# Four small sums per token: from VectorE to GpSimd and ScalarE, in a four-layer Mamba tower

**Profiler page.** One profiled execution on the slowest core, in us unless ns is written; L12 is line 12 of the kernel. 1 busy time (PEld: TensorE's weight loads), 2 busy tenths in 40 slices (PEclk: granted clock), 3 DMA queues, 4 the chain that ended last, 5 costly groups with the idle time before them and its releaser, 6 DMA issues.

```text
span 858.9 us, 13009 instructions
## 1 busy us (share of the span) xinstructions
PE 737.6 (86%) x3887; PEld 338.4 (39%) x3887; DVE 709.2 (83%) x1158; ACT 536.8 (62%) x985; POOL 569.1 (66%) x732
## 2 busy tenths in 40 slices
PE   7676768999998999989999999899899898898782
PEld 4444413334334344353343343433533434223361
DVE  5477718989989889889799898898897988987687
ACT  0374585867868877777677778677777876113231
POOL 0274883885987968868869778599688785312233
PEclk9985769999999999999999999999999999899996
DMA  8100593883965847848739468668395594686011
GB/s 289 56 26 13 121 222 95 198 222 82 222 178 130 210 107 176 216 122 207 210 82 216 114 163 217 169 145 228 94 211 142 118 234 119 139 225 148 7 38 56
DMA packets 59785, 128.06 MB, mean 149 GB/s; under 512 B 9812, under 2 KB 15236, under 8 KB 59204
## 3 DMA queue, kind: packets, MB, share of 16 engines
q1 hardware_dynamic: 59716, 127.23, 58.8%
HBM read 74.48 MB, written 52.72 MB: 148 GB/s over the span
## 4 chain that ended last, share of the span: by engine, by line
PE 27%; POOL 26%; DVE 21%; ACT 10%; issue 8%; SPq 5%; DMA 2%; POOLq 0%; DVEq 0%; ACTq 0%
POOL pads L633 13%; POOL xi L633 4%; POOL late L648 4%; DVE late L1331 4%; PE dense_ps L911 3%; PE readout L949 3%; PE decay L963 3%; PE dense_ps L1007 3%; ACT prods L766 2%; SPq L519 2%; PE sums L988 2%; PE dense_ps L901 2%; DVE xs L1242 2%; PE dense_ps L927 2%; ACT pads L758 1%
## 5 line engine op out<-in xcount | busy, mean ns | idle before, releaser
L766 ACT ACTIVATE prods<-pads,par_sb 128x384 f32<-128x384 f32 x276 | 156.6, 608 | 25.0 <-POOL xi L633 16.6
L901 PE MATMUL dense_ps<-xT,win_sb 128*128 128x384 f32 x384 | 151.2, 521 | 20.2 <-ACT gate_sb L739 10.5
L633 POOL TENSOR_TENSOR pads<-pads,prods 128x384 f32<-128x384 f32 x138 | 149.4, 1083 | 28.6 <-ACT prods L766 15.5
L633 POOL TENSOR_TENSOR xi<-xi,prods 128x384 f32<-128x384 f32 x138 | 138.1, 1011 | 13.9 <-ACT prods L766 0.5
L1335 DVE TENSOR_TENSOR late<-inject,late 128x1024 f32<-128x1024 f32 x88 | 107.8, 1225 | 9.2
L974 PE MATMUL inject<-late,lu 28*64 28x512 f32 x768 | 111.0, 649 | 1.6 <-DVE late L1335 0.5
L1331 DVE SCALAR_TENSOR_TENSOR late<-decay,late 128x1024 f32<-128x1024 f32 x88 | 106.8, 1214 | 5.0 <-PE decay L963 4.6
L901 PEld LDWEIGHTS dense_ps<-xT,win_sb 128*128 128x128 f32 x384 | 67.7, 194 | 102.7 <-DVE xs L1289 23.7
L949 PE MATMUL readout<-late,lq 128*48 128x512 f32 x384 | 106.5, 630 | 0.8 <-DVE late L1321 0.7
L963 PE MATMUL decay<-late,cst_sb 24*64 24x512 f32 x704 | 100.2, 640 | 7.0 <-DVE late L1331 4.9
L648 POOL TENSOR_TENSOR late<-gate_sb,late 128x512 f32<-128x512 f32 x36 | 63.9, 1774 | 57.7 <-ACT late L814 57.6
(11 more groups left out here) (165 smaller groups left out, 1370.2 us busy)
## 6 DMA issues: line engine op xcount, KB each, us to landing
xd<-xs SPq DMA_DIRECT2D x48, 448.0 KB, 6.6
late<-xd SPq DMA_DIRECT2D x96, 224.0 KB
xd<-xs SPq DMA_DIRECT2D x48, 384.0 KB, 6.1
late<-xd SPq DMA_DIRECT2D x88, 192.0 KB
yd<-xs SPq DMA_DIRECT2D x48, 192.0 KB, 4.8
late<-yd SPq DMA_DIRECT2D x72, 128.0 KB, 4.2
late<-xd SPq DMA_DIRECT2D x88, 96.0 KB
win_sb<-w_in SPq DMA_DIRECT2D x4, 1024.0 KB, 7.2
```

The costliest lines, as they stand in the source:

```text
L633: nc.gpsimd.tensor_tensor(acc, acc, by_time(prods[:, m % CRING, :]), ALU.add).then_inc(added, 1)
L766: nc.scalar.activation(prods[:, m % CRING, :], pads[:, v, c, SEQS * k:SEQS * k + UT], ACT.Copy, scale=par_sb[:, l % 2, w + k:w + k + 1]).t ...
L901: mm = nc.tensor.matmul(dense_ps[:, b, 0:UT], win_sb[:, k, o:o + P], xT[:, k, UT * i:UT * i + UT], start=(k == 0), stop=(k == KH - 1))
```

**Timings so far.**

| | before |
|---|---|
| median of 3 runs | 857.87 us |
| the profiled execution | 860.68 us, span 858.9 us |
| PE (TensorE) busy | 737.6 us, 86% |
| DVE (VectorE) busy | 709.2 us, 83% |
| ACT (ScalarE) busy | 536.8 us, 62% |
| POOL (GpSimd) busy | 569.1 us, 66% |
| chain that ended last, by engine | PE 27%, POOL 26%, DVE 21%, ACT 10%, issue 8%, DMA queue 5% |

**Task.**

```python
proj = jnp.einsum('bsd,pd->bsp', x_inner, x_proj_w[l])
dt_raw, Bm, Cm = (proj[..., :1], proj[..., 1:1 + N], proj[..., 1 + N:])     # N = 16
dt = jax.nn.softplus(dt_raw * dt_proj_w[l][:, 0] + dt_proj_b[l])
def step(h, inp_t):
    dt_t, x_t, B_t, C_t = inp_t
    h = h + dt_t[..., None] * (h * A + x_t[..., None] * B_t[:, None, :])
    return h, jnp.einsum('bdn,bn->bd', h, C_t)
y = scan(step) + x_inner * D[l]
y = layernorm(y) * sigmoid(res)
x = res_x + jnp.einsum('bsd,hd->bsh', y, out_proj_w[l])
```

**Modification.** The three products of B and C per unit are made by GpSimd. ScalarE then goes over each of the four rows of 16 with a copy that scales by `Y_SCALE` and adds up into `cb`; the separate reduction and scaling on VectorE are gone. `cb` keeps its place in the common list. `cb_step` now counts four per unit instead of five.

```diff
+                elif kind == "cb":            # GpSimd
+                    _, l, i = item
+                    u = unit(l, i)
+                    bm, cm = pr[:, :, 1:1 + N], pr[:, :, 1 + N:XP]
+                    moved(pool, ("projn", l, i))
+                    if u:
+                        pool.wait_ge(cb_step, 4 * u)
+                    else:
+                        pool.wait_ge(cst_step, 9)
+                    nc.gpsimd.tensor_tensor(cbt[:, 2], cm[:, 1], bm[:, 0], ALU.mult).then_inc(cb_made, 1)
+                    nc.gpsimd.tensor_tensor(cbt[:, 0:2], cm[:, 0:2], bm[:, 0:2], ALU.mult).then_inc(cb_made, 1)
+                    pool.wait_ge(cb_made, 3 * u + 1)
+                    nc.gpsimd.tensor_tensor(cbt[:, 3], cbt[:, 2], powers[:, 2], ALU.mult).then_inc(cb_made, 1)
...
                 elif kind == "projn":         # ScalarE
-                        act.wait_ge(cb_step, 5 * u)
+                        act.wait_ge(cb_made, 3 * u)
...
+                elif kind == "cb":
+                    u = unit(*item[1:])
+                    act.wait_ge(cb_made, 3 * (u + 1))
+                    if u:
+                        act.wait_ge(i_step, 4 * u)
+                    for k in range(4):
+                        nc.scalar.activation(cbt[:, k], cbt[:, k], ACT.Copy, scale=Y_SCALE,
+                                             accum_out=cb[:, k:k + 1]).then_inc(cb_step, 1)
...
-                elif kind == "cb":            # VectorE
-                    _, l, i = item
-                    u = unit(l, i)
-                    bm, cm = pr[:, :, 1:1 + N], pr[:, :, 1 + N:XP]
-                    moved(dve, ("projn", l, i))
-                    nc.vector.tensor_tensor(cbt[:, 0:2], cm[:, 0:2], bm[:, 0:2], ALU.mult).then_inc(cb_step, 1)
-                    nc.vector.tensor_tensor(cbt[:, 2], cm[:, 1], bm[:, 0], ALU.mult).then_inc(cb_step, 1)
-                    dve.wait_ge(cb_step, 5 * u + 2)
-                    nc.vector.tensor_tensor(cbt[:, 3], cbt[:, 2], powers[:, 2], ALU.mult).then_inc(cb_step, 1)
-                    dve.wait_ge(cb_step, 5 * u + 3)
-                    nc.vector.tensor_reduce(cb[:], cbt[:], AX.X, ALU.add).then_inc(cb_step, 1)
-                    dve.wait_ge(cb_step, 5 * u + 4)
-                    nc.vector.tensor_scalar(cb[:], cb[:], Y_SCALE, None, ALU.mult).then_inc(cb_step, 1)
...
                 elif kind == "iadd":
-                    dve.wait_ge(cb_step, 5 * (u + 1))
+                    dve.wait_ge(cb_step, 4 * (u + 1))
```

More of the change, by code:

```diff
@@ L379, in build @@
         lq_zeroed, picked_done = sem("lq_zeroed"), sem("picked_done")
+        cb_made = sem("cb_made")
         z_done, sp_done, dt_done, v_done, pa_made, pb_made, cb_step, i_step = (
```

**After the run.** The edit cost 0.85% of the run time.

The changed kernel takes 866.64 us (median of 8 runs, 864.21 to 869.44) against 859.36 us for the kernel before (8 runs, 855.0 to 863.61): ratio 1.0085, 95% interval 1.0055 to 1.0116. It is slower by just under one per cent.

The account below looks back on a forecast made before the run. The prediction took the chain through PE, VectorE, PE's matmuls and ScalarE's first drain of the next unit as the bound; 0.7 to 1.3 us a unit made 857.9 + 10 = 868 us, predicted as 867, range 854 to 877.

Parts of the forecast that it names:

- GpSimd's three products: After the gate on GpSimd: about 0.3 us each; as a later rival, they put off the reciprocal deviations by 0.7 us.
- The direction and the size: Whole kernel: 8 to 15 us slower over 11 or 12 units, 867 us; chance of over 1% slower 0.55.
- the base: Time of the kernel before, 857.9 us, to which the forecast added 10 us.
- the delay on ScalarE: From `sexp` and `sln` on, every later ScalarE item comes 1.9 to 2.5 us later in a unit.
- VectorE's saving: Five small instructions before the scan step, 1.84 us, 12 times, 22 us; can't pay back the loss at the drain.
- The wait for GpSimd: Ahead of ScalarE's table load: ScalarE waits from 314.38 until about 315.1 us for the products, 0.7 us.
- a copy with its accumulator read: Four on ScalarE after the wait for GpSimd: 0.3 to 0.45 us each, 1.2 to 1.8 us in all.
- The room on ScalarE: Idle time ahead of the normalisation at 322.80: takes up 1.23 us, leaving 0.7 to 1.3 us at the drain.

**Why the prediction was right in its time, and where its sum was off.**

**What caused the measured loss.** The change delays ScalarE by 1.12 us per unit ahead of the table load for the exponential, and ScalarE's fixed order hands this on: exponential, normalised tile, logarithm, copy of the transposed tile `xT` out of PSUM, then TensorE's matmuls on `picked` (the projection's B columns, laid out by VectorE), which wait for that copy, and from there the drain: ScalarE's first copy for the next unit (`pads<-dense_ps`). In a unit at full clock the matmuls started 10.09 us after the projection's copy-out before and 10.62 us after, and the drain came at 15.99 and 16.62 us. With the same four copies moved behind these items the kernel took 858.2 us against 857.9 before; where the change has them it took 866.6 us. Adding four such copies to the kernel before, with VectorE and GpSimd as they were, gave 863.1 us. GpSimd's three products are no rival: in the kernel with the copies moved they stood where the change has them.

**The direction and the size** (predicted 867 us, of a delay of 8 to 15 us over the units): right, 866.6 us. The forecast added 9 to 10 us to 857.9; measured are 7.3 us on 859.4, so the base, which came out 1.5 us higher over eight runs than over three, helped. The close number is in part luck: the delay on ScalarE was put too high, room for it was counted that does not help, and VectorE's saving was put at nothing, and these errors cancelled in part.

**The delay on ScalarE** (predicted 1.9 to 2.5 us a unit): 1.12 us. Two terms were too large. The wait for GpSimd was put at 0.7 us, but shows only 0.22 us of idle time (2.8 us over ten units). And a copy with its accumulator read was put at 0.3 to 0.45 us; the two instructions (0.20 and 0.19 us) overlap, so four pairs take 0.9 us with their gap.

**The room on ScalarE** (predicted: 1.23 us of idle time ahead of a later normalisation takes up that much): this step was wrong. TensorE's wait for the copy of `xT` comes ahead of that idle time, so nothing on TensorE's path is taken up there: in the ninth unit the idle time ahead of the normalisation went from 0.93 us to none, and the drain was late all the same. There the matmuls on `picked` start 9.50 us after the projection when VectorE's work is left out; with the table load 0.79 us late (four copies added to the kernel before), 1.12 us (the change) or 1.92 us (the change with eight copies) they start at 10.29, 10.62 and 11.42 us. In this unit, at full clock up to these matmuls, the delay is passed on one for one. An idle gap counts as slack only if nothing ahead of it, on the delayed engine, feeds the chain.

**VectorE's saving** (predicted: it can't pay anything back): half right. In the kernel before, VectorE's path reached the same matmul at 10.09 us, 0.59 us behind ScalarE's 9.50. Removing the work lets the start move up to ScalarE's path and no further. From projection to drain that is 15.49 instead of 15.99 us, 0.5 us a unit at full clock, and the whole kernel without the work of eleven units took 854.6 us against 857.9, though VectorE was busy 14.8 us less. What is left of the change is 1.12 - 0.59 = 0.53 us at the matmul and 0.63 us at the drain (16.62 against 15.99).

**TensorE's clock** (not in the sum). In the stretch from projection to drain, the units with some half clock (1.2 instead of 2.4 GHz) were 5 of 10 before and 7 of 10 after, in one profile each. There are two places for it. One is the start of the stretch, in five units before and six after. The other is around the matmuls on `picked` and behind them: no unit of ten before, two after (the second and the tenth), nine with the copies doubled. In three of the four units where both kernels had it, the loss was 0.1 us or less, as both took 16.5 to 16.8 us; the fourth, the second unit of the kernel, took 15.0 before and 16.8 after. Of the 6.9 us that the ten stretches lost together, only 1.3 us lie in the two units at full clock in both, and 4.0 us in the second and tenth unit, where the changed kernel had more half clock. One unit of the changed kernel took 18.20 us, with 2.32 us for matmuls that otherwise take 1.56. With the copies doubled eight of ten units were slowed in this way (18.9 to 19.6 us), and the kernel took 883.7 us. Ahead of these matmuls TensorE had waited for ScalarE 1.45 and then 1.35 us in that unit, and 2.23 and 1.35 us in the ninth with the copies doubled, with one group of four matmuls (0.63 us) between; in the kernel before, the ninth unit shows 1.01 and 1.10 us, for VectorE. The same two waits as in the slowed unit stand in three other units of the changed kernel (1.44 to 1.45 and 1.35 us) without a fall, so they were not enough by themselves. The Trainium skill, "TensorE: Matmul & The Clock Gate", section "What's actually happening", says that half rate is the default state and that activity releases it; the runs agree in so far as the fall came in each of the eight units with 2.23 us or more and in one of four with some 1.45 us. The mean granted clock over the runs also goes with the time: 0.9455 with VectorE's work left out (854.6 us), 0.943 before, 0.942 with the copies moved (858.2 us), 0.940 with four copies added to the kernel before (863.1 us), 0.935 with the change, 0.926 with the copies doubled. An estimate: within 30 executions of the kernel before, 0.01 less clock went with some 4.5 us more, so the 0.008 between before and change would go with some 3.5 of the 7.3 us. But a delay that leaves TensorE idle can itself lower the clock, and how much of the loss is clock and how much the delay itself was not separated.

**Left open.** The kernel with the sums moved later has the same stretch as the one without the work (15.50 and 15.49 us), yet it takes 858.2 us and not 854.6. The profiles can't say where the 3.6 us lie: the two executions that were profiled took 855.07 and 855.55 us, so they don't show the difference. The time from the first projection to the second is 59.3 us in one and 55.8 us in the other, but it varies with the kernels in a way that was not followed up. Nor was it followed up why GpSimd's share of the chain rose from 26% to 36%.

**What to carry to other kernels.**

Before work is moved from one engine to another, find the item where their two paths meet and the distance between them: the gain is capped by it (0.59 us here, of 1.9 us removed), while the receiving engine pays from its first item that feeds the meeting point. Put small work behind that item, not ahead of it; the same four copies a few places later cost 8 us less (858.2 against 866.6). When a delay leaves TensorE idle longer, look at the granted clock of the next matmuls too.

**What the runs showed of the hardware.**

- A ScalarE copy of 128x16 with an accumulator is two records, 0.20 and 0.19 us, that overlap: one pair every 0.2 us. Four of them per unit, 0.79 us, cost 5.2 us when added to the kernel before, but 16 us when added to the change (23.2 us over the kernel before, and the change 7.3).
- More than half of that step was clock in the profiled executions: the ten stretches from projection to drain were 19.0 us longer than in the change, of which 0.8 us each were put in. Matmuls of 1.56 us took 2.48 us in the ninth unit and 2.93 us in the fifth, behind waits of 2.23 and 1.35 us and of 2.35 and 0.89 us.
- VectorE's small products with two SBUF inputs took 1.13 to 1.29 us beside GpSimd's gate and 0.16 to 0.19 us alone, so their busy time is no measure of what their removal gains.
